# The first token tile alone through norm and gate, with reordered weight loads and queues in the first chunk iteration

**Profile.** The page is one execution under the profiler, slowest core; times in us unless marked ns, Lnnn a source line. Parts: engine busy times, 40 slices in busy tenths (PEclk is TensorE's granted clock), DMA queues, the critical chain, the costliest instruction groups (busy, mean ns, idle before and its releaser), DMA issues.

```text
span 332.2 us, 9138 instructions
## 1 busy us (share of the span) xinstructions
PE 303.8 (91%) x3810; PEld 199.2 (60%) x3810; DVE 246.8 (74%) x586; ACT 174.2 (52%) x322; POOL 43.9 (13%) x67
## 2 busy tenths in 40 slices
PE   0799999999999997899978999998999999998996
PEld 0376687878888886796435455555555534444454
DVE  5964477787878769687998955577888856889662
ACT  1148966474757572665532654443655564726440
POOL 4000031010101010104000053893000000000000
PEclk9999999999999999999999999999999999999999
DMA  6990000000000000000000000000000000000002
GB/s 196 333 360 27 2 4 3 2 4 2 5 2 4 2 2 2 4 3 3 2 0 0 3 0 1 2 0 4 1 3 4 1 4 1 2 0 0 12 22 95
DMA packets 7136, 9.27 MB, mean 28 GB/s; under 512 B 1221, under 2 KB 5957, under 8 KB 7097
## 3 DMA queue, kind: packets, MB, share of 16 engines
q1 hardware_dynamic: 7096, 8.70, 8.0%
HBM read 7.59 MB, written 1.05 MB: 26 GB/s over the span
## 4 chain that ended last, share of the span: by engine, by line
PE 64%; DVE 20%; ACT 10%; issue 4%; DMA 1%; SPq 0%; DVEq 0%; ACTq 0%
PE bank L399 10%; PE bank L666 8%; PE bank L556 7%; PE bank L648 6%; PE bank L568 5%; PE bank L678 5%; PE bank L608 4%; PE bank L431 3%; PE bank L344 2%; PE bank L697 2%; ACT scratch L836 2%; PE bank L390 2%; PE bank L358 2%; PE bank L469 2%; DVE scratch L1320 2%
## 5 line engine op out<-in xcount | busy, mean ns | idle before, releaser
L1395 DVE TENSOR_REDUCE nmx<-bank 128x4 f32<-128x1024 f32 x32 | 37.6, 1213 | 13.9 <-PE bank L648 13.7
L1002 ACT ACTIVATE scratch<-bank 128x512 f32<-128x512 f32 x64 | 33.6, 599 | 24.1 <-PE bank L666 24.1
L556 PE MATMUL bank<-xnT,W 128*128 128x512 f16 (+1 forms) x192 | 43.9, 380 | 2.4 <-DVE scratch L1320 1.7
L556 PEld LDWEIGHTS bank<-xnT,W 128*128 128x128 f16 (+1 forms) x192 | 18.1, 100 | 26.1 <-issue 6.2
L399 PE MATMUL bank<-xnT,Wq 128*128 128x128 f32 x256 | 31.8, 279 | 2.0 <-DVE scratch L1236 2.0
L399 PEld LDWEIGHTS bank<-xnT,Wk 128*128 128x128 f32 x256 | 30.9, 196 | 3.1 <-ACT scratch L863 1.8
L399 PE MATMUL bank<-xnT,Wk 128*128 128x128 f32 x256 | 32.0, 280 | 0.7 <-ACT scratch L863 0.7
L666 PE MATMUL bank<-region 32*128 32x512 f32 x128 | 31.8, 631 | 0.8 <-ACT region L976 0.8
L399 PEld LDWEIGHTS bank<-xnT,Wq 128*128 128x128 f32 x256 | 30.0, 192 | 4.0 <-DVE scratch L1236 3.5
L927 ACT ACTIVATE scratch<-bank 128x512 f32<-128x512 f32 (+1 forms) x24 | 14.3, 594 | 27.0 <-PE bank L556 27.0
L568 PE MATMUL bank<-W,region 128*128 128x256 f16 x192 | 25.0, 273 | 2.3 <-DVE Xe L1333 1.6
(11 more groups left out here) (152 smaller groups left out, 536.2 us busy)
## 6 DMA issues: line engine op xcount, KB each, us to landing
Wk<-in_wk SPq DMA_DIRECT2D x1, 1024.0 KB, 7.2
Wq<-in_wq SPq DMA_DIRECT2D x1, 1024.0 KB, 7.3
out<-Xe SPq DMA_DIRECT2D x8, 128.0 KB, 1.7
region<-in_w1t SPq DMA_DIRECT2D x1, 704.0 KB, 8.5
region<-in_w2t SPq DMA_DIRECT2D x1, 704.0 KB, 9.4
region<-in_w3t SPq DMA_DIRECT2D x1, 640.0 KB, 9.1
Xe<-in_x SPq DMA_DIRECT2D x4, 128.0 KB, 2.2
Xe<-in_x SPq DMA_DIRECT2D x1, 512.0 KB, 4.2
```

What stands on the lines that cost most here:

```text
L556: last = nc.tensor.matmul(bank[0:r, up_bank(g) + j, :], w[:, k, m * P:m * P + r], xp[:, k, c * HT:(c + 1) * HT], start=(k == 0 and part == ...
L1002: nc.scalar.activation(prob[:, u % SLOTS, s % 2, :], bank[:, SCORE_BANKS[s], :], ACT.Exp, scale=HD ** -0.5).then_inc(sems["prob_in"], 1)
L1395: nc.vector.tensor_reduce(to[:, 2 * pair:2 * pair + 2, half, :], bank[:, b0:b0 + 2, :].rearrange("p j (i k) -> p j i k", i=2), AX_X, ALU.m ...
```

**Timings so far.**

| | us |
|---|---|
| median of three runs | 333.7 |
| the profiled execution | 334.0 |
| its span in the profile | 332.2 |
| TensorE (PE) busy | 303.8 (91%) |
| VectorE (DVE) busy | 246.8 (74%) |
| ScalarE (ACT) busy | 174.2 (52%) |

**Computes.**

```python
x = hidden_states                       # (4, 256, 256)
n = layernorm(x)
q = (n @ Wq).reshape(B, T, 8, 128)      # Wq, Wk: 256 x 1024
k = (n @ Wk).reshape(B, T, 8, 128)
v = (n @ Wv).reshape(B, T, 8, 32)
gk = log_sigmoid(n @ Wgk1 @ Wgk2 + bgk2) / 16     # low rank: 256 -> 16 -> 1024
# chunks of 64 tokens, state S per head (128 x 32)
Bc = cumsum(gk within the chunk); Blast = Bc[-1]
S = exp(Blast) * S + (k * exp(Blast - Bc)).T @ v
O = (q * exp(Blast)) @ S + colsum(tril blocks of (q exp(Bc)) (k exp(-Bc)).T) * v
x = x + silu(norm(O + n @ Wg) * ln_w + ln_b) @ Wo
# then: x += ffn(layernorm(x)); x += attention(layernorm(x)); x += ffn(layernorm(x))
```

**Change tried.** The first norm now runs in three parts: tile 0, tiles 1 to 3, tiles 4 to 7 (`FIRST`). The inverse root is Ln and Exp on ScalarE with one Newton round on VectorE. TensorE begins with ten products on a tile of ones and has two more single ones later. The loads of the stacked gate weights move ahead of the key weights, and the second half of x moves behind them. `low_rank(1)` follows the key projection and the first cumulative sum, `gate(1)` stands between the two query halves, and `split_rows` is cut around `log_gate(0)`. `queries(n, 0)` moves ahead of `magnitude(1)` in iteration 0 and ahead of `square_y` later. The waits for all weights ahead of the loop are placed where they are used.

```diff
--- before.py
+++ after.py
@@ -183,6 +183,7 @@
         w_gla = sem("w_gla")
         w_const = sem("w_const")
         fills = sem("fills")
+        filled = sem("filled")
         w_ffn = sem("w_ffn")
         w_att = sem("w_att")
         padded = sem("padded")
@@ -219,7 +220,7 @@
             for n in ("xT_ps", "xh_in", "xl_in", "up_ps", "sig_in", "hid_in", "hh_in", "hl_in", "down_ps"):
                 sem(f"{n}{s}")
         sem("xT3_ps")
-        for n in ("stat_in3", "agg_in3", "lv_in3", "root_in3"):
+        for n in ("stat_in3", "agg_in3", "lv_in3", "root_in3", "stat_in1", "agg_in1", "lv_in1", "root_in1"):
             sem(n)
         sem("xT3_in")
 
@@ -244,6 +245,8 @@
 
         Y_BANK, O_BANK, U_BANK = [7] * NT, [7] * NT, [6] * NT
         Y_BANK[NT - 3], O_BANK[NT - 1], U_BANK[NT - 1] = 6, 0, 1
+
+        FIRST = (range(0, 1), range(1, HTT), range(HTT, NT))
 
         def rows_of(m):
             return min(P, F - m * P)
@@ -293,20 +296,21 @@
             def chunks(w):
                 return w.rearrange("(k p) n -> p k n", p=P)
 
-            for t in range(HTT):
+            sp.dma_start(X[0][:, 0, :], x_v[:, 0, :]).then_inc(sems["x_in0"], 16)
+            sp.dma_start(cf[:, :], const_f).then_inc(w_const, 16)
+            for t in range(1, HTT):
                 sp.dma_start(X[0][:, t, :], x_v[:, t, :]).then_inc(sems[f"x_in{t}"], 16)
-            sp.dma_start(cf[:, :], const_f).then_inc(w_const, 16)
             sp.dma_start(Wg1[:, :, :], chunks(wgk1)).then_inc(w_gate, 16)
             sp.wait_ge(padded, 1)
             sp.dma_start(Wg2[0:LOW, :], wgk2).then_inc(w_gate, 16)
             sp.dma_start(Wg2[ONE_ROW:ONE_ROW + 1, :], bgk2.rearrange("(a n) -> a n", a=1)).then_inc(w_gate, 16)
-            sp.dma_start(X[0][:, HTT:, :], x_v[:, HTT:, :]).then_inc(sems[f"x_in{HTT}"], 16)
-            sp.dma_start(Wk[:, :, :], chunks(wk)).then_inc(w_k, 16)
             for part in range(GP):
                 sp.dma_start(rawg[part * LOW:(part + 1) * LOW, :], wgk2).then_inc(w_stack, 16)
             for part in range(3):
                 sp.dma_start(rawg[GS + part:GS + part + 1, :],
                              bgk2.rearrange("(a n) -> a n", a=1)).then_inc(w_stack, 16)
+            sp.dma_start(Wk[:, :, :], chunks(wk)).then_inc(w_k, 16)
+            sp.dma_start(X[0][:, HTT:, :], x_v[:, HTT:, :]).then_inc(sems[f"x_in{HTT}"], 16)
             sp.dma_start(Wq[:, :, :], chunks(wq)).then_inc(w_q, 16)
             sp.dma_start(Wvg[:, :, 0:VD], chunks(wv)).then_inc(w_vg, 16)
             sp.dma_start(Wvg[:, :, VD:], chunks(wg)).then_inc(w_vg, 16)
@@ -345,10 +349,22 @@
                                                    xn[:, c * HTT + t, k * P:(k + 1) * P], ident)
                 last.then_inc(sems[name], 1)
 
+            def turn_first(i, banks):
+                for t in FIRST[i]:
+                    pe.wait_ge(sems["xn_in1"], t + 1)
+                    for k in range(KC):
+                        last = nc.tensor.transpose(bank[:, banks[k], (t % HTT) * P:(t % HTT + 1) * P],
+                                                   xn[:, t, k * P:(k + 1) * P], ident)
+                last.then_inc(sems["xnT_ps"], 1)
+
+            def warm(count):
+                for _ in range(count):
+                    nc.tensor.matmul(bank[:, 7, 0:P], ones[:, :], ones[:, :], start=True, stop=True)
+
             def low_rank(i):
 
                 b, tok = LOW_PARTS[i]
-                pe.wait_ge(sems["xnT_in"], KC * (2 if i == 2 else 1))
+                pe.wait_ge(sems["xnT_in"], KC * (i + 1))
                 if i == 1:
                     pe.wait_ge(sems["wg1s_in"], 1)
                 if i == 2:
@@ -447,24 +463,29 @@
                 last.then_inc(sems["wo_ps"], 1)
 
 
+            pe.wait_ge(filled, 1)
+            warm(10)
             pe.wait_ge(w_const, 16)
-            turn(1, 0, 4, "xnT_ps")
+            turn_first(0, (4, 5))
+            warm(1)
             pe.wait_ge(w_gate, 48)
             pe.wait_ge(padded, 2)
             low_rank(0)
+            warm(1)
             gate(0)
-            low_rank(1)
+            turn_first(1, (2, 3))
             pe.wait_ge(w_k, 16)
-            pe.wait_ge(sems["xnT_in"], KC)
             project(0, Wk, 0, "kt_ps")
             project(0, Wk, 1, "kt_ps")
-            pe.wait_ge(w_q, 16)
-            pe.wait_ge(w_vg, 32)
-            pe.wait_ge(w_gla, 48)
+            pe.wait_ge(sems["xnT_in"], 2 * KC)
+            cumsum(0)
+            low_rank(1)
             def project_v(n):
                 t = ORDER[n]
                 if n:
                     pe.wait_ge(sems["es_in"], n)
+                else:
+                    pe.wait_ge(w_vg, 32)
                 for k in range(KC):
                     last = nc.tensor.matmul(bank[:, 6, :], xnT[:, k, t * P:(t + 1) * P], Wvg[:, k, :],
                                             start=(k == 0), stop=(k == KC - 1))
@@ -488,9 +509,8 @@
                 last.then_inc(sems["p_ps"], 1)
 
             for n in range(NT - 1):
-                if n == 0:
-                    cumsum(n)
-                gate(n + 1)
+                if n:
+                    gate(n + 1)
                 if n:
                     pe.wait_ge(sems["kkT_in"], 2 * n - 1)
                     project(n, Wk, 0, "kt_ps")
@@ -506,21 +526,28 @@
                 if n:
                     pe.wait_ge(sems["kkT_in"], 2 * n)
                     project(n, Wk, 1, "kt_ps")
+                if n == 2:
+                    pe.wait_ge(w_gla, 48)
                 if n >= 2:
                     project_y(n - 2)
+                if n == 0:
+                    pe.wait_ge(w_q, 16)
                 for hb in range(2):
                     pe.wait_ge(sems["kk_in"], 2 * n + hb + 1)
                     project(n, Wq, hb, "qt_ps")
+                    if n == 0 and hb == 0:
+                        gate(1)
                     if n and hb == 0:
                         read_state(n - 1)
                 project_v(n)
                 if n == 0:
                     pe.wait_ge(sems["eb_in"], 1)
-                    turn(1, 1, 2, "xnT_ps")
+                    pe.wait_ge(sems["us_in"], 1)
+                    turn_first(2, (3, 7))
                 turn_keys(n)
+                blocks(n)
                 if n == 0:
                     low_rank(2)
-                blocks(n)
 
             n = NT - 1
             pe.wait_ge(sems["kkT_in"], 2 * n - 1)
@@ -822,14 +849,31 @@
                 nc.scalar.activation(ysq[:, :, :], ysq[:, :, :], ACT.Exp, scale=-1.0).then_inc(sems["ez_in"], 1)
 
 
+            def root_first(i):
+                at = slice(FIRST[i][0] % HTT, FIRST[i][-1] % HTT + 1)
+                act.wait_ge(sems["agg_in1"], i + 1)
+                nc.scalar.activation(na[:, at], mv[:, FIRST[i][0]:FIRST[i][-1] + 1, 1], ACT.Ln,
+                                     bias=eps[:, :]).then_inc(sems["lv_in1"], 1)
+                act.wait_ge(sems["lv_in1"], i + 1)
+                nc.scalar.activation(ny[:, at], na[:, at], ACT.Exp, scale=-0.5).then_inc(sems["root_in1"], 1)
+
+            def turned_first(i, banks):
+                at = slice(FIRST[i][0] * P, (FIRST[i][-1] + 1) * P)
+                act.wait_ge(sems["xnT_ps"], i + 1)
+                for k in range(KC):
+                    nc.scalar.activation(xnT[:, k, at], bank[:, banks[k], FIRST[i][0] % HTT * P:FIRST[i][-1] % HTT * P + P],
+                                         ACT.Copy).then_inc(sems["xnT_in"], 1)
+
             act.preload_act_table_set("natural_log_exp_and_others")
-            turned("xnT_ps", "xnT_in", 0, 4, xnT)
+            act.wait_ge(fills, 1)
+            root_first(0)
+            turned_first(0, (4, 5))
+            root_first(1)
             act.wait_ge(padded, 3)
             turned_low(0)
             magnitude(0)
             decay(0)
-            turned_low(1)
-            act.wait_ge(fills, 1)
+            turned_first(1, (2, 3))
             def decayed(n, sign, done):
                 cum = bank[:, 2:4, :].rearrange("p c (h t) -> p h c t", t=CH)
                 to = (eN if sign < 0 else eB).rearrange("p h (c t) -> p h c t", t=CH)
@@ -872,18 +916,26 @@
                 decayed(n, -1.0, "en_in")
                 if n >= 2:
                     turned_y(n - 2)
+                if n == 0:
+                    turned_low(1)
                 decayed(n, 1.0, "eb_in")
                 if n == 0:
+                    root_first(2)
+                else:
+                    decay(n + 1)
+                    act.wait_ge(sems["o_ps"], n)
+                queries(n, 0)
+                if n == 0:
                     magnitude(1)
-                decay(n + 1)
-                if n:
+                else:
                     square_y(n - 1)
-                for hb in range(2):
-                    queries(n, hb)
+                queries(n, 1)
+                if n == 0:
+                    decay(1)
                 values_blocks(n)
                 values_gates(n)
                 if n == 0:
```

(63 more changed lines are left out.)

**Effect.** Run time went down by 1.6%.

The changed kernel takes 328.6 us (median of 4 runs, 328.35 to 329.86) beside 333.98 us of the kernel before (333.69 to 334.74, the earlier three and one taken beside it): a ratio of 0.9843, 95% interval 0.9812 to 0.9874. The profiled execution took 328.56 us with a span of 326.5 us, 5.7 us less than before.

The account below looks back on a forecast made before the run. The prediction took the first 40 us as the place of the gain, with the key weights' landing as next limit. An early sum partly given back left 3 us: 333.7 - 3.0 = 330.7 us, range 328.8 to 333.2.

Parts of the forecast that it names:

- the first sentence: Whole kernel: the change acts only in the first 40 us of a 332.2 us span.
- the 3 us of the start: First state update moves from 40.04 to about 37 us; 3 us should reach the end through a chain without fixed times.
- First gate between 7 and 10 us: Start of the kernel: one tile alone, ScalarE root and one Newton round put the first gate there, some 5 us earlier.
- Key weights landed at 12.5 to 14, first cumulative sum begun at 17.5 to 18.5: First iteration: key weights land behind nine small transfers; with 4.36 us of projection the sum starts about 6 us earlier.
- Half of the early sum given back within the first iteration, 3 us left: First iteration, behind the sum: low rank, gate 1 and longer VectorE and ScalarE queues leave about 3 of 6 us.
- The other outcome: First iteration: slow TensorE during the key weights' wait and longer queues outweigh the early start, about 334.6 us; slower: 0.10.

**Why the prediction was wrong.**

It forecast 330.7 us, faster by 3.0, and at best 328.8; measured were 328.6 us, faster by 5.4 by the medians. The direction and the size of the gain at the start were right; a second gain was left out.

**The main cause.** The gain is two gains. About 3.4 us come from the first iteration: its first product of keys and values into the state (`add_keys`) starts at 36.68 instead of 40.04 us. About 2.1 us (of 2.39 in the stretches between the `add_keys` that follow) come from the iterations n = 2, 3, 4 and 6, where ScalarE's copy of the first half of the queries (`queries(n, 0)`) no longer stands behind a square (`square_y`) that waits for VectorE. Moved alone in the kernel before, the copy gave 1.76 us (332.18 us); put back alone in the changed kernel, it cost 1.5 us (330.12 us), and the old idle times of VectorE (1.04 us) and TensorE (0.58 us) came back with it. Without the copy's move the change is worth 3.8 us (330.12 beside 333.94 us), which lies inside the forecast range. The remaining 0.3 us, in the first stretch, does not belong to the copy: it stays when the copy is put back, and its source is not shown.

**The step that failed** is the first sentence, that the change acts in the first 40 us (and, ahead of it, in the first five digits of the page), so that nothing is added behind them and only the 3 us of the start reach the end. The start's gain did reach the end: behind the eighth `add_keys` both kernels take 179.3 to 179.4 us. But the change also reorders ScalarE's queue in iterations 1 to 6, between 40 and 139 us, and the prediction passed over these lines of the diff. So a term that measured 1.5 to 2.1 us stood at nothing, and no reason was given for it. The profile before had the answer in the stretch from 71.8 to 88.1 us: TensorE idle for 0.78 us in two waits, VectorE for 1.04 us, all going back to a query copy that ScalarE started only after a square.

**First gate between 7 and 10 us: right.** It ran from 7.69 to 9.67 us.

**Key weights landed at 12.5 to 14, first cumulative sum begun at 17.5 to 18.5: right, nearly.** TensorE waited for the weights until 13.26; the sum began at 18.55. With the 4.36 us that the prediction gave the key projection, its own landing times make 16.9 to 18.4; the projection took 5.36 us. With the key weights loaded ahead of the stacked gate weights the projection began at 10.15 and the first `add_keys` came 2.18 us earlier still, so this landing is what bounds the start of the changed kernel.

**Half of the early sum given back within the first iteration, 3 us left: the size right (3.36), in part by luck.** The sum came 5.2 us earlier and not 6, and 1.8 us of it were given back and not 3: two errors that nearly cancel. The prediction counted the stacked low rank behind the sum as a cost. It is the contrary: put back ahead of the key projection it cost 3.02 us at the first `add_keys` and 2.9 us in all (331.49 us), since it waits there for tiles 1 to 3, while behind the sum it fills a wait of 1.96 us. The early first tile is needed as well: with tile 0 2.57 us later, and the clock fallen behind the longer wait, 2.1 us were lost (330.67 us). These two losses cannot be added up to the gain. The first gate, the turn of tiles 1 to 3 and the key weights all stand before the key projection, and the last of them sets its start.

**The other outcome, 334.6 us if TensorE falls to its slow pace while it waits for the key weights: the fall happened, but it cost little.** TensorE waited 2.77 us for the key weights, its granted clock then read 0.50 (1.2 GHz), and the projection took 5.36 us, against 4.36 before and 3.74 in the run with the key weights loaded first, where the granted clock stayed at 1.00. That is 1.0 to 1.6 us and not enough to turn the result. The page "TensorE: Matmul & The Clock Gate" of the Trainium skill, section "What's actually happening", says that throttled is the default state and activity releases it; the projection's two paces, 3.74 us at a granted 1.00 and 5.36 us behind the idle time, agree. The twelve products on ones did not help: without them the gate was slow again (3.78 us), yet the kernel took 328.28 us, since the slower gate and the turn behind it used up little more than the wait for the key weights.

**What stays open.** How much the early tile is worth without the clock's part was not separated, and the 3.4 us of the start were not divided among its other edits (the three-part norm, the shorter root, the order of the loads).

**What to carry to other kernels.**

Read every hunk of a diff against the steady loop first: a half microsecond of order in a loop is paid in every turn in which the engine that sets the pace waits for it (here four of seven), and one copy behind an instruction that waits for another engine is found by looking for a short idle time with the same releaser in iteration after iteration. At the start, list all that must be there before the first long product and price a change by the last of them; making another one faster, by warming products or an early tile, brings nothing beyond that. Where an engine is going to wait in any case, put the work that nobody needs yet into that wait.

**What the runs showed of the hardware.**

In this kernel, warming TensorE helped only up to the next wait: with twelve products on ones the first gate ran in 1.98 instead of 3.78 us, and after 2.77 us without work the granted clock read 0.50 until about 16.5 us. The length of one wait did not decide it alone. In the run with the key weights first TensorE idled 2.39 us and the granted clock stayed at 1.00; in the run with the first tile later it idled 2.32 us, then another 0.40 us behind two short groups of products, and the clock read 0.50.

In the kernel before, the granted clock reads 1.00 from the start, though the first gate took 3.78 us and the second, of the same shape, 1.98. These are the stretches with the first gate in the kernel before and, behind it, in the run with the first tile later, where the gate took the same 3.78 us:

```profile
13.00:16.80 3.80, 3.73 (x5) 1.19 (x5) 3.66 (x9) 0.02 (x1) 0.00 (x0) 1.00 1.03 362
...
10.60:13.20 2.60, 2.60 (x4) 1.13 (x4) 2.53 (x6) 0.00 (x0) 0.00 (x0) 0.50 1.01 390
```

The gate is as slow at a recorded 1.00 as at 0.50. So that column does not show the slow pace at the beginning of the execution, and the durations have to be read beside it.
